# Scaling quantised chains inside PSUM in the attention stage of an eight-core layer stack

### Which function is being tuned?

```python
def _dequant_matmul(x, qw, scales):                  # GS = 128, ZERO = 8
    w = (qw.astype(jnp.float32) - ZERO) * jnp.repeat(scales, GS, axis=0)
    return x @ w

q = _dequant_matmul(x, qw_q, scales_q)               # 2048 -> 32 heads of 128
k = _dequant_matmul(x, qw_k, scales_k)               # 2048 -> 8 heads of 128
v = _dequant_matmul(x, qw_v, scales_v)               # 2048 -> 8 heads of 128
q, k = _apply_rope(q, cos, sin), _apply_rope(k, cos, sin)
scores = jnp.einsum('bhqd,bhkd->bhqk', q, k) / math.sqrt(HD)
attn = jax.nn.softmax(jnp.where(causal, scores, min), axis=-1)
ctx = jnp.einsum('bhqk,bhkd->bhqd', attn, v)
return _dequant_matmul(ctx, qw_o, scales_o)          # 4096 -> 2048
```

### Which lines change?

- A set keeps one PSUM bank as its chain. Before tile k is added, the whole bank is multiplied in place by scale(k-1)/scale(k), and after the last tile by the last scale; the sums then stand scaled in the bank. V and the outputs are scaled into SBUF at the last tile.
- The multiplication is one VectorE operation of 128x512 with the four scales broadcast, or four ScalarE operations of 128x128, for three tiles of eight. GpSimd adds nothing to sums any more.
- Four chains are worked in turn, tile by tile, so a chain's next tile comes four tiles later. The output projection is four chains of 32 tiles after all of V, K and Q, and the heads' context stays in SBUF. The heads' attention steps lie 16 tiles apart instead of 22.
- The ratios of the scales are computed at the start of the stage and behind the V steps (a reciprocal on VectorE, a product on GpSimd). A zero scale is replaced by 1e-20.
- Six tables (scales, rope, mask and others, 1.1 MB) are loaded at the start of stage m instead of stage g. The term of the zero point is added by matmuls into the chain's bank, and is no longer copied into the accumulator.

```diff
+def g_order():
+    for first in range(0, N_QKV, 4):
+        for k in range(KD):
+            for c in range(first, first + 4):
+                yield c, k
+    for h in range(O_PAIRED):
+        for c in range(O_CHAINS):
+            yield N_QKV + c, h
+    for pair in range(0, O_CHAINS, 2):
+        for h in range(O_PAIRED, NH):
+            for c in range(pair, pair + 2):
+                yield N_QKV + c, h
...
+        def chain_bank(c):
+            return banks[c % CHAIN_BANKS]
+        def by_scalar(n):
+            return n % 8 in (1, 4, 7)
+        def scaled_to(c, k):
+            if c in V_SETS and k == KD - 1:
+                return VT[c][:, :, :]
+            if c >= N_QKV and k == NH - 1:
+                return OUT[c - N_QKV][:, :, :]
+            return blocks4(chain_bank(c)[:, :])
...
-        BEGIN, APART = 20, 22
+        FIRST_SCORES, APART = 4 * KD * 2 + 4, 16
...
         @block.gpsimd
-                pool.tensor_tensor(dst, dst, src, ALU.add).then_inc(z_added, 1)
...
+                pool.tensor_tensor(ST[:, part, 0:KD - 1, :], ST[:, part, 0:KD - 1, :], INV[:, part, 1:KD, :], ALU.mult)\
+                    .then_inc(ratios_done, 1)
...
         @block.vector
-                        dve.scalar_tensor_tensor(out=dst, in0=src, scalar=scale, in1=dst, op0=ALU.mult, op1=ALU.add)\
-                           .then_inc(summed, 1)
+            def tile(n, c, k):
+                if by_scalar(n):
+                    return
+                wait_ratios(dve, n)
+                dve.wait_ge(st.codes_used, n + 1)
+                dve.tensor_tensor(scaled_to(c, k), blocks4(chain_bank(c)[:, :]), ratio(c, k).unsqueeze(2).broadcast_to([P, 4, P]),
+                                  ALU.mult).then_inc(scaled[False], 1)
...
         @block.scalar
-                        last = act.activation(dst, bank[:, (2 * e + j) * P:(2 * e + j + 1) * P], ACT.Copy, scale=scale)
+            def tile(n, c, k):
+                if not by_scalar(n):
+                    return
+                wait_ratios(act, n)
+                act.wait_ge(st.codes_used, n + 1)
+                dst, src = scaled_to(c, k), blocks4(chain_bank(c)[:, :])
+                for j in range(4):
+                    last = act.activation(dst[:, j, :], src[:, j, :], ACT.Copy, scale=ratio(c, k)[:, j:j + 1])
+                last.then_inc(scaled[True], 1)
...
         @block.tensor
+            def wait_bank(c):
+                if c >= CHAIN_BANKS:
+                    old = c - CHAIN_BANKS
+                    if old in V_SETS:
+                        wait_scaled(pe, last_tile(old))
+                    else:
+                        pe.wait_ge(rope_mult, ropes_until(old))
+            def tile(n, c, k):
+                if n % GROUP == 0:
+                    st.wait_loaded(pe, "g", n)
+                if k == 0:
+                    wait_bank(c)
+                else:
+                    wait_scaled(pe, TILE_AT[c, k - 1])
+                ...
+                for j in range(4):
+                    cols = slice(j * P, (j + 1) * P)
+                    pe.matmul(bank[:, cols], codes[:, cols], high[:, k, :], start=k == 0 and j == 0, stop=False, skip_group_check=True)
+                    mm = pe.matmul(bank[:, cols], codes[:, cols], low_part[:, k, :], start=False, stop=True, skip_group_check=True)
+                mm.then_inc(st.codes_used, 1)
-                for half in range(2):
-                    if half == 0:
-                        bank = vector_bank(p)
-                        if p >= NB:
-                            pe.wait_ge(summed, sums_until(2 * (p - NB) + 1))
-                    ...
```

More of the change, by code:

```diff
@@ L58, with gqa_tables @@
 NH = NKV * REP
-ZERO = 8.0
+ZERO_POINT = 8.0
 CODE_SCALE = 512.0
[L63 to L69, removed]
+SETS = [(m, i) for m, count in (("v", 2), ("k", 2), ("q", NKV)) for i in range(count)]
+N_QKV = len(SETS)
+O_CHAINS = D // NT
+O_PAIRED = NH - REP
+def g_order():
[10 more added lines that the diff above has]
+                yield N_QKV + c, h
+G_ORDER = list(g_order())
+G_TILES = len(G_ORDER)
+TABLES = 6 * 16
+def gqa_tables(arena):
+    return (arena.sb("ST", [P, N_QKV, KD, 4]), arena.sb("STO", [P, 4 * O_CHAINS, NH]), arena.sb("SNO", [P, NT]),
+            arena.sb("rope", [P, 2, P]), arena.sb("mask", [P, P]), arena.sb("sel", [P, NKV]))
+TABLE_BYTES = 4 * (N_QKV * KD * 4 + 4 * O_CHAINS * NH + NT + 2 * P + P + NKV)
 EXPERTS = 16
@@ L898, in xattn_mlp @@
         banks = s.banks
-        ar = Arena(nc, "m_", env["after_parts"], env["end"])
+        ar = Arena(nc, "m_", env["after_parts"], env["tables_at"])
+        ST, STO, SNO, rope, mask, sel = env["tables"] = gqa_tables(Arena(nc, "tables_", env["tables_at"], env["end"]))
         read_w = ar.shared("read_w", env["early"], EARLY_BYTES)
@@ L932, in _ @@
                 sp.dma_start(dst, src).then_inc(small_loaded, 16)
+            for dst, src in ((ST[:, :, :, :].rearrange("p a b c -> p (a b c)"), t["g_scales"]),
+                             (STO[:, :, :].rearrange("p a b -> p (a b)"), t["g_scales_o"]), (SNO[:, :], t["g_scale_rows_o"]),
+                             (rope[:, :, :].rearrange("p a b -> p (a b)"), t["g_rope"]), (mask[:, :], t["causal"]),
+                             (sel[:, :], t["kv_of_head"])):
+                sp.dma_start(dst, src).then_inc(env["tables_loaded"], 16)
             st.load(sp, "m")
@@ L1110, in grouped_query_attention @@
     HALF = P // 2
-    ZB = 7
     WARM = 12
-    CB = 4
     V_TOP = 16384.0
+    TINY = 1e-20
     R, ident, st = env["R"], env["ident"], env["weights"]
[L1117 to L1124, removed]
+    V_SETS, K_SETS, Q_SETS = range(0, 2), range(2, 4), range(4, 4 + NKV)
+    TILE_AT = {c: n for n, c in enumerate(G_ORDER)}
     with ExitStack() as ctx:
@@ L1128, in grouped_query_attention @@
         banks = s.banks
-        ar = Arena(nc, "g_", env["after_parts"], env["end"])
+        ar = Arena(nc, "g_", env["after_parts"], env["tables_at"])
         SN = ar.shared("SN", env["early"], EARLY_BYTES)
@@ L1135, in grouped_query_attention @@
         XL = low.sb("XL", [P, KD, P], F16)
+        ST, STO, SNO, rt, mask, sel = env["tables"]
+        INV = low.sb("INV", [P, N_QKV, KD, 4])
+        INVO = low.sb("INVO", [P, 4 * O_CHAINS, NH])
+        OUT = [low.sb(f"OUT{n}", [P, 4, P]) for n in range(O_CHAINS)]
         pick = ar.sb("pick", [P, 160], F16)
@@ L1158, in grouped_query_attention @@
         PT = ar.sb("PT", [P, REP, P])
-        CH = [ar.sb(f"CH{n}", [P, REP, P], F16) for n in range(CB)]
-        CL = [low.sb(f"CL{n}", [P, REP, P], F16) for n in range(CB)]
+        VT = [ar.over(old, "VT_" + old, [P, 4, P]) for old in ("E", "PT")]
+        CH = ar.sb("CH", [P, NH, P], F16)
+        CL = low.sb("CL", [P, NH, P], F16)
         nmax = ar.sb("nmax", [P, 2, REP])
@@ L1211, in grouped_query_attention @@
         out_turned = s.sem("out_turned")
-        out_steps = s.sem("out_steps")
+        out_added = s.sem("out_added")
         row_stats_done = s.sem("row_stats_done")
         block = ctx.enter_context(nc.Block())
[L1215 to L1227, removed]
@@ L1270, in grouped_query_attention @@
[L1270 to L1287, removed]
@@ L1289, in previous_rows @@
[L1289 to L1301, removed]
-                    h()
-                pair(p // SET_PAIRS, p % SET_PAIRS * 2, p)
-            for at in sorted(x for x in hooks if x >= PAIRS):
+        V_MAX, V_SCALES, V_SCALED, O_INVERTED = 3, 9, 13, 14
@@ new lines, in grouped_query_attention, with steps_of, last_tile, wait_scaled @@
+        CHAIN_BANKS = 6
+        score_bank, value_bank = banks[CHAIN_BANKS:]
+        x_banks = banks[4:8]
+        def chain_bank(c):
+            return banks[c % CHAIN_BANKS]
+        def out_bank(n):
+            return banks[4 + n]
+        def by_scalar(n):
+            return n % 8 in (1, 4, 7)
+        def steps_of(c):
+            return NH if c >= N_QKV else KD
+        def last_tile(c):
+            return TILE_AT[c, steps_of(c) - 1]
+        def wait_scaled(eng, n):
+            act = by_scalar(n)
+            eng.wait_ge(scaled[act], sum(by_scalar(x) == act for x in range(n + 1)))
@@ new lines, in ratio, with wait_ratios @@
+        def ratio(c, k):
+            if c >= N_QKV:
+                return STO[:, 4 * (c - N_QKV):4 * (c - N_QKV) + 4, k]
+            return ST[:, c, k, :]
+        def scaled_to(c, k):
[4 more added lines that the diff above has]
+            return blocks4(chain_bank(c)[:, :])
+        def wait_ratios(eng, n):
+            c, k = G_ORDER[n]
+            if k == 0 and c in (V_SETS[0], V_SETS[1], Q_SETS[0], Q_SETS[1], N_QKV, N_QKV + 1):
+                eng.wait_ge(ratios_done, 1 + (c >= Q_SETS[0]) + (c >= N_QKV))
@@ L1305, in run, with ropes_until @@
+        def ropes_until(c):
+            return c - K_SETS[0] + 1
+        def run(eng, tile, hooks):
+            for n in range(G_TILES):
+                for h in hooks.get(n, ()):
+                    h()
+                tile(n, *G_ORDER[n])
```

(125 more changed lines are left out.)

250 lines of the change are left out of this document (62 added, 188 removed).

### What did one profiled run look like?

How to read it: one execution, slowest core, us unless ns; L and a number is a source line. 1 busy time by engine, 2 the same in 40 slices (tenths; PEclk the granted TensorE clock), 3 DMA queues, 4 the chain that set the end, 5 groups by cost and what they waited for, 6 DMA issues and landing times. The chain is left out here.

```text
span 485.0 us, 11344 instructions; the slowest of 8 cores (476.9 to 485.0 us)
## 1 busy us (share of the span) xinstructions
PE 409.8 (84%) x3958; PEld 357.8 (74%) x3958; DVE 387.4 (80%) x955; ACT 315.8 (65%) x988; POOL 291.8 (60%) x252
## 2 busy tenths in 40 slices
PE   3939898679899789997788999888988899769986
PEld 2928787667687689886778988887877786757664
DVE  2887617367965869689899899999988799868796
ACT  1535623547675128796588898898889898627471
POOL 0453002367933218898699888888788899840652
PEclk9968788677887878898789899999999999989999
DMA  6999940046787169999999999999999999995001
GB/s 197 331 346 309 340 159 1 17 160 184 230 267 235 38 190 289 336 333 347 310 299 334 346 334 306 332 330 307 329 339 312 331 331 343 300 344 200 1 0 45
DMA packets 37724, 122.26 MB, mean 252 GB/s; under 512 B 7442, under 2 KB 7954, under 8 KB 37412
## 3 DMA queue, kind: packets, MB, share of 16 engines
q1 hardware_dynamic: 34434, 120.45, 76.1%
q10 hardware_dynamic: 3234, 1.09, 1.0%
HBM read 120.99 MB, written 0.52 MB: 251 GB/s over the span
## 5 line engine op out<-in xcount | busy, mean ns | idle before, releaser
L1695 PE MATMUL g_bank<-g_low_XH,ring 128*128 128x128 f16 x768 | 100.3, 231 | 13.7 <-DVE g_low_acc L1428 11.6
L245 POOL TENSOR_TENSOR WL<-ring,WH 128x512 fp32r<-128x512 f32 x49 | 68.0, 1400 | 68.9 <-ACT WH L236 68.7
L1428 DVE SCALAR_TENSOR_TENSOR g_low_acc<-g_bank,g_low_ST,g_low_acc 128x128 f32<-128x128 f32 x380 | 101.8, 339 | 8.4 <-PE g_bank L1696 8.4
L1696 PE MATMUL g_bank<-g_low_XL,ring 128*128 128x128 f16 x768 | 100.2, 231 | 0.0
L1695 PEld LDWEIGHTS g_bank<-g_low_XH,ring 128*128 128x128 fp8e4 x768 | 79.3, 104 | 18.6 <-issue 14.2
L236 ACT ACTIVATE WH<-ring 128x512 fp32r<-128x512 f32 x105 | 62.3, 628 | 33.1 <-PE f_bank L267 10.9
L1696 PEld LDWEIGHTS g_bank<-g_low_XL,ring 128*128 128x128 fp8e4 x768 | 79.9, 104 | 1.5 <-issue 1.3
L1379 POOL TENSOR_TENSOR g_low_acc<-g_low_acc,g_z 128x512 f32<-128x512 f32 (+1 forms) x54 | 67.2, 1245 | 9.8 <-ACT g_z L1587 3.9
L245 DVE TENSOR_TENSOR WL<-ring,WH 128x512 fp32r<-128x512 f32 x56 | 55.0, 1021 | 18.9 <-ACT WH L236 18.8
L1428 DVE SCALAR_TENSOR_TENSOR g_acc_o<-g_bank,g_low_STO,g_acc_o 128x128 f32<-128x128 f32 x248 | 66.4, 341 | 1.6 <-PE g_bank L1696 1.4
L1695 PE MATMUL g_bank<-g_CH,ring 128*128 128x128 f16 x512 | 60.7, 219 | 4.5 <-ACT g_z L1587 2.3
(11 more groups left out here) (336 smaller groups left out, 873.0 us busy)
## 6 DMA issues: line engine op xcount, KB each, us to landing
ring<-in_g_stream SPq DMA_DIRECT2D x160, 512.0 KB, 8.8
ring<-in_m_stream SPq DMA_DIRECT2D x26, 512.0 KB, 19.0
ring<-in_f_stream SPq DMA_DIRECT2D x24, 512.0 KB, 19.9
ring<-in_a_stream SPq DMA_DIRECT2D x8, 512.0 KB, 17.9
residual<-in_x SPq DMA_DIRECT2D x4, 256.0 KB, 5.9
early<-in_a_read SPq DMA_DIRECT2D x1, 1024.0 KB, 13.7
early<-in_m_read SPq DMA_DIRECT2D x1, 1024.0 KB, 5.6
early<-in_g_scale_rows SPq DMA_DIRECT2D x1, 768.0 KB, 7.0
```

The lines of the kernel that those rows point to most:

```text
L245: eng.tensor_tensor(self.WL[n % PART_SLOTS][:, :], self.tile(name, t), f32(self.WH[n % PART_SLOTS][:, :]), ALU.subtract).then_inc(self.lo_ ...
L1428: dve.scalar_tensor_tensor(out=dst, in0=src, scalar=scale, in1=dst, op0=ALU.mult, op1=ALU.add)\
L1695: pe.matmul(y, codes[:, c], high, start=True, stop=False)
L1696: mm = pe.matmul(y, codes[:, c], low, start=False, stop=True)
```

### How long did it take before?

| what | value |
|---|---|
| median time, 3 runs | 487.02 us |
| span of the profiled execution (core 2, the slowest) | 485.0 us |
| spans of the 8 cores | 476.9 to 485.0 us |
| busy PE / DVE / ACT / POOL | 409.8 / 387.4 / 315.8 / 291.8 us |
| DMA, whole span | 122.26 MB, mean 252 GB/s |
| stream of stage g | 160 transfers of 512 KB, 8.8 us to landing |

### What happened to the run time?

New time over old: 1.014, so slower.

The changed kernel took 491.96 us (median of 4 runs, 491.41 to 492.59), beside 487.12 us before on the same chip: a ratio of 1.014, 95% interval 1.0073 to 1.0208. Every ratio here compares fast runs alone, those in which no die was slowed, while the times beside it are medians of all runs, so it is not their quotient. The forecast was 469 us, 455 to 482.

A forecast was written before the change was run, and what follows sets the result against it. The prediction took the transfers to bound the quantised attention stage once scaling was cheaper, ending it 24 us sooner, with 6 us given back for chain waits: 487 - 24 + 6 = 469 us, range 455 to 482 with 8 in 10.

The forecast's parts named there:

- that the transfers alone would then bound the stage: In the quantised attention stage, 136 transfers at 330 GB/s take 216 us, so it could end 24 us sooner.
- The term for the chain's waits: In the attention stage, 6 us given back because a chain waits for its own scaling four tiles back.
- 0.58 us a tile: TensorE's cost in the attention stage, its matmul count unchanged at 0.07 us each.
- VectorE's broadcast operation: In five attention-stage tiles of eight, one 128x512 scaling costs about 0.68 us, so 0.42 us a tile instead of 0.53.
- ScalarE's four: In three attention-stage tiles of eight, four scaling operations, 0.43 us a tile instead of 0.57; the exponentials remain.
- The rotations of the queries: In the attention stage, rotations should be cheaper, being no longer beside GpSimd; no size given.
- The last layer: The part after the attention stage was to keep its length, with no gain or loss.

### Why was the forecast wrong?

**Main cause.** Two limits stood behind the work that the change took away, and either is enough to keep the time: the first by the runs below, the second by the traces. The first is the barrier at the end of the attention stage. No engine passes it before SyncE has issued the 24 transfers of the last stage, and this was done at 420.2 us before and 421.5 us after on a core at full clock. These are SyncE's issues and VectorE's last work ahead of the barrier (start, us, what), on core 0 before and on core 3 after:

```profile
382.20 37.95 SPq L212 DMA_DIRECT2D ring<-in_f_stream  x24
420.25 1.28 DVE L1530 BATCH_NORM_STATS2 row_stats<-residual 128x6 f32<-128x512 f32 x2
```

```profile
384.91 36.59 SPq L238 DMA_DIRECT2D ring<-in_f_stream  x24
419.89 1.28 DVE L1479 BATCH_NORM_STATS2 row_stats<-residual 128x6 f32<-128x512 f32 x2
```

Before, VectorE came to the barrier at most 2.4 us after SyncE on any core, so hardly more than that could be won inside the stage. With all scaling between the tiles left out, the kernel still took 485.3 us, and a core at a clock of 0.93 took 476.9 us, as one at 0.94 had in the kernel before. In that kernel TensorE was done early and stood 17.4 us at the barrier.

The second limit is the one that the changed kernel itself ran into, and it kept the stage from getting shorter: TensorE kept all its matmuls, and the waits that the change removed came back in equal size. At like clock its recorded waits between the first and the last tile were 29.0 us before and 28.6 us after, and the stretch took 238.1 and 241.5 us. Before, TensorE waited mostly for VectorE's accumulations (14.6 us). Now it waits for a chain's own scaling, four tiles back in most of the stage (17.5 us for ScalarE, 10.5 us for VectorE). The loss of 1.4% in the first set of runs is no slower code: in a second set of 13 runs the ratio was 0.996 (0.9902 to 1.002), and cores at a mean clock of 0.90 or more took 479.45 us changed and 479.25 us before.

**The step that failed: that the transfers alone would then bound the stage, so that it could end at 394 us.** The forecast took 136 transfers at 330 GB/s, 216 us, as the length of the stage once the scaling was cheap. It left out that 24 more have to be issued before the barrier opens. With the queue full SyncE issued one in 1.6 us, 38.6 us for the 24, until 421.4 us. An estimate from the two figures is 216 + 38.6 = 254.6 us, and the kernel without scaling between the tiles took 249.6 to 253.9 us from its first tile to the first matmul of the last stage. Its tiles alone took 227 to 232 us and not 216, with 22.3 us of waits for the ring, and the last one was issued at 400 to 408 us.

With 12 of those 24 transfers issued in the last stage instead, the same kernel took 474.5 us on another chip, the stretch fell to 235 to 237 us, and TensorE's wait at the barrier from 17.4 to 3.5 us. Each of these two kernels ran once. With one tile in 16 moved from ScalarE to VectorE, this later issue and the computation complete, the ratio to the kernel before was 0.9753 (0.9675 to 0.983), where the moved tile alone had given 0.996. The barrier opened no earlier than 421.8 us on any core of any kernel that kept the old issue. In the measured change SyncE came last on one core only, by 0.3 us; on the seven others VectorE's statistics came 1.4 to 5.8 us after it, behind TensorE. So the later issue alone should bring next to nothing there, which no run shows.

**The term for the chain's waits was mis-sized: 6 us forecast, 28 us measured.** It named the right mechanism. It missed that the wait recurs: 1.3 us once and 1.85 us seven times in the eight head steps, as four exponentials and a context copy fill 1.85 us of ScalarE's queue just ahead of a chain's scaling; and up to 2.9 us behind VectorE's reciprocals of the scales, whose 128x512 operation takes 3.3 us. With one tile in 16 moved from ScalarE to VectorE the waits for ScalarE fell to 3 us, but 8.8 us of waits for VectorE's context operation came up. The tiles then took 235 to 239 us, and as SyncE reached the barrier 5 to 12 us after VectorE, the time was still 487.0 us.

**TensorE's own work was never added up.** By its timeline of the kernel before, at full clock, the tiles' matmuls take about 147 us and its other work (scores, values, zero terms, transposes) 53 us. That is 200 us of 238, so 38 us of waits and small gaps were left to win, and only if the chains caused no waits. The forecast had divided TensorE's busy time by its matmuls and called the result 0.58 us a tile, about 185 us for 320 tiles, which leaves out the other work. The sum of 200 us lies below 216 and does not refute the forecast by itself, but it shows how little room it left for waits.

**What was right.** The operations cost what was forecast: 0.69 us for VectorE's broadcast operation (0.68 forecast) and 0.28 us for each of ScalarE's four (0.29 forecast). The rotations of the queries fell to 0.68 us, from 1.0 and 1.6 us. They now read PSUM instead of SBUF and have no GpSimd work beside them, and no run separates the two. The last layer kept its length, 54.3 and 55.1 us. A gain that the forecast did not count was 5 us between the last tile and the last stage (12.7 to 7.7 us), which the 3.4 us longer stage and the 1.6 us later start used up.

**Why the first set of runs showed a loss.** In the profiled execution six cores had a spell of clock 0.81 from about 128 to 288 us, into the stage that TensorE holds, and took 488 to 490 us. Two cores of the kernel before had it from 43 to 205 us and took 484 to 485 us, and when the changed kernel had it early, in the second set of runs, it took 485 to 486 us. That this spell fell late by chance, and not through the change, is what the second set suggests; one profiled execution of the changed kernel with a late spell on six cores, and one with an early spell on two cores and none on the others, do not prove it.

The Trainium skill, "TensorE: Matmul & The Clock Gate", section "Seeing it yourself", names a limiter that takes the clock of a whole die to 13/16. By that page the 0.81 is this limiter. The trace agrees on the level (0.81), but not on the die: cores 2 and 3 had it from 43 us while cores 0 and 1 of the same die ran at 1.0, and there the measurement decides. The Trainium skill, "Perfetto Trace Analysis", section "Identifying the Most-Contended Engine", warns that the busy share of TensorE's matmuls is not a good measure of how close a kernel is to its limit. Here the row read 208.9 us busy of the 238.1 us from the first to the last tile, and the sum of its own work gave 200 us, so the trace agrees, though the two lie only 9 us apart.

### What carries over to other kernels?

Before cutting work from an engine that looks full, add up the own instructions of the engine next to it on the path: here TensorE had 200 of 238 us, so relief elsewhere could win 38 us at the most, and only if it made no new wait. A chain that needs another engine between its steps waits for that engine's whole queue; look for the blocks in it (exponentials, reciprocals) that are longer than the slack of the chain. And where a queue that issues prefetches takes part in a stage's barrier, the stage can't end before those are issued: move the tail of the issue behind the barrier. Before forecasting a gain in a stage, see which engine reaches its barrier last and how far behind it the next one is: here VectorE came at most 2.4 us after SyncE.

### What did the runs show of the hardware?

- SyncE's issue of a 0.5 MB transfer took 0.33 us with room in the queue and 1.6 us on average when it was full, so the issuing engine itself becomes as slow as the transfers.
- The granted clock held 0.81, with dips to 0.5, for about 160 us on some cores and then went back to 1.0 under the same kind of work; at 0.81 a tile matmul took 0.066 us instead of 0.056.
- VectorE's reciprocal of 128x512 floats took 3.34 us, one of 128x256 1.75 us, against 0.69 us for a multiplication of the larger shape.
- With half the matmuls in each tile the mean clock fell from about 0.9 to 0.80 to 0.85, and 29 to 34% of the remaining tile matmuls of the changed kernel ran at a clock of 0.5, about 0.105 us apart instead of 0.056.
